# A hand-written schedule of side work, with its slot numbers changed

## The chip, the cores and the metric

One core of a Trainium2 chip runs the whole program. The time is the device time of one execution in microseconds (us), from a few executions of the same program; the median is given. The work is spread over five engines, each with its own queue of instructions that it takes in order: PE (TensorE, matrix products), DVE (VectorE), ACT (ScalarE), POOL (GpSimd) and SP (SyncE, which here only issues DMAs). They meet through semaphores.

## The reference

The kernel computes a four-stage block on X of 4 x 2048 x 256 (float32), 16 heads of 16 channels:

```python
x = x + attention_a(layernorm(x))   # causal softmax(q k' / 4) v, then o_proj
x = x + ffn(layernorm(x))           # r = sigmoid(xr W_r); k = relu(xk W_k)^2; r * (k W_v)
x = x + attention_b(layernorm(x))   # k = decayed scan of x W_k', normed; q = k one row later
                                    # v = mix of v and v one row later, normed; causal softmax
x = x + ffn(layernorm(x))
```

In the ffn, xr and xk mix each row with the row before it by mu_r and mu_k. The causal scores of 4 batch elements, 2 attentions, 16 heads and 2048 x 2048 positions are by far most of the work.

## The kernel before

**The main stream.** There are 8 attentions (A and B, batch elements 0 to 3), in the order A0, A1, B0, B1, A2, A3, B2, B3. Each has 4 groups of 4 heads, so there are 32 head groups, numbered 0 to 31. A head group is cut into 68 slots (`NG`): the queries go in four chunks of 512, which take slots 0 to 4, 5 to 17, 18 to 38 and 39 to 67. At each slot PE computes the scores of the slot 3 ahead (8 matmuls of 512 columns, L860), ACT takes their exp (L816), POOL masks the diagonal ones (L719, two slots ahead of their use), and at about every second slot PE multiplies the probabilities of two slots by the values (L1067, 8 matmuls). The products of a chunk pile up in PSUM bank 6 or 7, in turn. When a chunk ends (slots 4, 17, 38, 67), DVE's `take` (L1411 to L1425) transposes it out of its bank and divides by the denominators.

**The side stream.** The layer norms, projections and ffns are cut into 64 jobs, one for each 512 rows: `P` (norm and q, k, v projections for an A attention), `MA` (o_proj, residual, ffn, norm, projections, scan and norms for a B attention) and `MB` (output projection, residual, ffn). A job's start slot comes from `job_list`; the tables `T_P`, `T_M` and `T_B` say how many slots after it each step stands. All engines write out their own part of a step at that slot, behind the main stream's work of the same slot. No engine looks ahead: the tables are the order of all five queues. An `MA` or `MB` job starts 4 slots ahead of a head group (`FRONT` = -4), so its offset 42 is slot 38 of the group; the jobs cover groups 4 to 27 with these tables (MA on 4 to 11 and 20 to 27, MB on 12 to 19, where a P job starts at slot 29 as well). The last MB jobs have a table of their own, `T_END`.

The steps of an MA job: `o0`, `o1` output projection (PE) and residual (DVE, L1262), then a layer norm (DVE, L1141 to L1150); `t0`, `t1` transposes of the normed rows (PE, L872), copied out by DVE (L1156); `diff` (POOL, L668) and `shift` (DVE, L1273); `k0`, `k1`, `r0`, `r1`, `f0`, `f1` the ffn; a second layer norm; `bt0`, `bt1` transposes again (L872, L1156); `bk`, `bv` projections; `w`, `u`, `vt` values; `len` the norms of keys and values (DVE, L1322 to L1348); `split` the keys cut into three bfloat16 parts (DVE, L1352 to L1173), `low` the last part (POOL, L643), `vb` the normed values (POOL, L697), `store` (SP). A P job's are `ln`, `t`, `u0` to `u3` (ACT, DVE and POOL cut each into three parts), `v`, `n` and `flag`.

**The banks.** A side step has no bank of its own. While one of banks 6 and 7 collects a query chunk's products, all side steps on PE use the other one, one after another; PE waits until the step before has been emptied (semaphores `part_emptied6`, `part_emptied7`). When the next chunk starts, that other bank becomes the collecting one, so the first product of a chunk (slots 6, 19, 40 and the next group's 1) waits for the last side step of the chunk before.

Of the kernel before, what the change touches and what calls it, by code (L numbers as in the profile page):

```python
# [12 lines left out]
P = 128  # L13
# [70 lines left out]
FRONT = -AHEAD - 1  # L84
# [19 lines left out]
class Job:  # L104
# [4 lines left out]
    def __init__(self, kind, b, c, att, t0, off=None):  # L109
# [3 lines left out]

T_P = {"load": -10, "ln": 0, "t0": 6, "t1": 8, "u0": 14, "u1": 16, "u2": 18, "u3": 20, "v0": 22, "v1": 24, "n0": 27,
       "n1": 29, "flag": 32, "store": 4, "end": 35}
T_M = {"load": -10, "o0": 0, "o1": 2, "t0": 12, "t1": 14, "diff": 14, "shift": 16, "k0": 18, "k1": 20, "r0": 26,
       "r1": 28, "f0": 30, "f1": 32, "out": 34}
T_B = {"bt0": 38, "bt1": 40, "bk0": 47, "bk1": 49, "bv0": 51, "bv1": 53, "w": 54, "u": 56, "vt0": 58, "vt1": 60,  # L120
       "len": 62, "split": 91, "vb": 70, "low": 94, "store": 98}
T_END = {"load": -10, "o0": 0, "o1": 2, "t0": 9, "t1": 11, "diff": 11, "shift": 13, "k0": 16, "k1": 18, "r0": 20,
         "r1": 22, "f0": 25, "f1": 27, "out": 30}
PE_PARTS = {"P": ("t0", "t1", "u0", "u1", "u2", "u3", "v0", "v1", "n0", "n1", "flag"),
# [1 line left out]
PE_PARTS["MA"] = PE_PARTS["MB"] + ("bt0", "bt1", "bk0", "bk1", "bv0", "bv1", "vt0", "vt1")  # L126
OFFSETS = {"P": T_P, "MA": {**T_M, **T_B}, "MB": T_M}


def job_list():  # L130
    def start(k, c):
        return (k * NHG + c) * NG

    jobs = [Job("P", 0, c, 0, -90 + 14 * c) for c in range(NCH)]
    for c in range(NCH):
        jobs.append(Job("P", 1, c, 1, start(0, c) + 2))
    for k, b in ((1, 0), (2, 1), (5, 2), (6, 3)):
        jobs += [Job("MA", b, c, k + 1, start(k, c) + FRONT) for c in range(NCH)]
    for k, b in ((3, 0), (4, 1)):
        for c in range(NCH):  # L140
            jobs.append(Job("MB", b, c, k, start(k, c) + FRONT))
            jobs.append(Job("P", b + 2, c, k + 1, start(k, c) + 29))
    jobs += [Job("MB", 2, c, 7, start(7, c) + FRONT if c < 3 else start(7, 2) + 32, T_END) for c in range(NCH)]

    jobs += [Job("MB", 3, c, 7, start(7, 3) + (16, 37, 58, 82)[c], T_END) for c in range(NCH)]
    jobs.sort(key=lambda j: j.t0)
    return jobs


JOBS = job_list()  # L150
FIRST_SLOT = -110
W_FIRST = (WQ, WK, WV)
# [54 lines left out]
def number(kinds, what, of=lambda j: 1):  # L207
    n = 0
    for j in JOBS:
        if j.kind in kinds:  # L210
# [13 lines left out]
               for _ in range(4 if j.kind == "P" else 2)]  # L224
NPARTS = 4
LN_ORDER = sorted((j.t0 + off, i, name) for i, j in enumerate(JOBS)
                  for name, off in {"P": (("ln", 0),), "MA": (("ln", 2), ("lnb", 32)), "MB": (("ln", 2),)}[j.kind])
for _n, (_, _i, _name) in enumerate(LN_ORDER):
    JOBS[_i].at[_name] = _n
JOB = {(j.kind, j.b, j.c): j for j in JOBS}  # L230
# [1233 lines left out]
```

## Time and profile before

| | |
|---|---|
| median of 3 runs | 3227.62 us (3222.3 to 3229.63) |
| the profiled execution's own time | 3227.62 us |
| its span, first to last instruction | 3224.8 us |
| PE busy | 2912.8 us, 90% |
| ACT busy | 2244.8 us, 70% |
| DVE busy | 1450.5 us, 45% |
| POOL busy | 845.2 us, 26% |
| mean granted PE clock | 0.958 |

The page lists the busy time of each engine, the busy share in 40 slices, the chain of work that ended last, the costliest lines, and what each engine waited for. A timeline names the instructions in order of time; behind a row stands the idle time of the engine before it and who ended it. An engine that is not the bottleneck may idle for free, so the waits of PE are those to read first. The head groups begin at 95 us; group 6 runs from about 611 to 703 us.

### The profile page before, as it was taken

The numbers are of one execution on the slowest core, as the hardware profiler recorded it, in microseconds if no ns is written. First come the engines' busy times: TensorE is split into PE (matmuls) and PEld (weight loads), VectorE is DVE, ScalarE is ACT, GpSimd is POOL, SyncE is SP. The second block draws the span as 40 slices with busy tenths as digits, with TensorE's granted clock in tenths as the row PEclk, the third lists the DMA queues.
The fourth block names the chain that finished last, engine by engine and source line by source line (L and its number), as shares of the span: only waits on it lengthen the run. The fifth ranks groups of instructions, "written<-read, shape, count | busy, mean of one in ns | idle before, by whom it ended". The sixth has DMA issues, their size and how long they took to land.

```text
span 3224.8 us, 99628 instructions
## 1 busy us (share of the span) xinstructions
PE 2912.8 (90%) x42980; PEld 1313.0 (41%) x42980; DVE 1450.5 (45%) x3534; ACT 2244.8 (70%) x2487; POOL 845.2 (26%) x1278
## 2 busy tenths in 40 slices
PE   6899999999999799997999999999999979999797
PEld 3344334444444344443444444444444434433343
DVE  5322235555455554434344334554555554422434
ACT  2688877777777477773777777777777746777462
POOL 3222223332323132221222222232333312311111
PEclk9999999999999799998999999999999989999898
DMA  4222222222322123222322222222222211222111
GB/s 134 87 83 72 79 58 73 65 71 61 81 60 63 43 63 100 75 71 60 92 76 69 77 85 86 62 71 66 61 71 69 70 51 49 69 63 81 39 57 39
DMA packets 229838, 225.61 MB, mean 70 GB/s; under 512 B 33221, under 2 KB 212933, under 8 KB 229320
## 3 DMA queue, kind: packets, MB, share of 16 engines
q1 hardware_dynamic: 228504, 217.47, 23.5%
q8 instruction: 379, 6.21, 0.8%
q14 instruction: 139, 1.14, 0.1%
q10 hardware_dynamic: 816, 0.79, 0.1%
HBM read 146.80 MB, written 71.32 MB: 68 GB/s over the span
## 4 chain that ended last, share of the span: by engine, by line
PE 71%; DVE 17%; issue 6%; ACT 2%; POOL 2%; DMA 1%; SPq 1%; DVEq 0%; ACTq 0%; POOLq 0%
PE ps L860 44%; PE ps L1067 23%; DVE xn L1150 3%; PE ps L872 3%; DVE ln_st L1141 3%; DVE pmax L1369 2%; ACT probs L816 2%; DVE nw_u L1131 1%; DVE nw_u L1133 1%; DVE nw_y L1135 1%; POOL buf_a L668 1%; POOL probs L719 1%; DVE ln_mv L1144 1%; DVE o_blk L1411 1%; DVE x_buf L1262 1%
## 5 line engine op out<-in xcount | busy, mean ns | idle before, releaser
L816 ACT ACTIVATE probs<-ps 128x1024 f32<-128x1024 f32 x2176 | 2090.8, 1054 | 667.5 <-PE ps L860 665.2
L860 PE MATMUL ps<-q_st,k_st 99*32 99x256 bf16 (+3 forms) x20480 | 1268.8, 351 | 43.3 <-issue 24.1
L1067 PE MATMUL ps<-probs,v_st 128*17 128x512 f32 (+3 forms) x10240 | 1183.6, 537 | 74.1 <-DVE o_blk L1411 37.9
L860 PEld LDWEIGHTS ps<-q_st,k_st 99*32 99x32 bf16 x20480 | 568.4, 97 | 844.6 <-issue 506.8
L719 POOL TENSOR_SCALAR_AFFINE_SELECT probs<-probs 128x256 f32<-128x256 f32 (+1 forms) x896 | 416.3, 483 | 1255.3 <-ACT probs L816 1246.4
L1067 PEld LDWEIGHTS ps<-probs,v_st 128*17 128x17 f32 x10240 | 290.6, 99 | 338.4 <-issue 77.3
L860 PE MATMUL ps<-xT,wT 128*32 128x512 f32 x2048 | 244.9, 594 | 1.3 <-DVE rest L1168 1.3
L1411 DVE STREAM_TRANSPOSE o_blk<-ps 128x512 f32<-128x512 f32 x128 | 90.8, 709 | 330.3 <-PE ps L1067 330.1
L643 POOL TENSOR_TENSOR parts<-rest,parts 128x512 bf16<-128x512 f32 x96 | 120.8, 1258 | 335.9 <-DVE parts L1173 335.9
L872 PE MATMUL ps<-ident,xn 128*128 128x128 f32 x512 | 93.8, 312 | 96.7 <-DVE xn L1150 70.6
L1262 DVE TENSOR_TENSOR x_buf<-x_buf,ps 128x512 f32<-128x512 f32 x64 | 44.0, 687 | 287.9 <-PE ps L860 287.4
L668 POOL TENSOR_TENSOR buf_a<-xf 128x512 f32<-128x512 f32 x64 | 79.5, 1243 | 333.2 <-DVE xf L1156 317.7
L1286 DVE SCALAR_TENSOR_TENSOR buf_v<-buf_v,ps 128x512 f32<-128x512 f32 x64 | 44.0, 688 | 271.9 <-PE ps L860 271.9
L872 PEld LDWEIGHTS ps<-ident,xn 128*128 128x128 f32 x512 | 60.8, 155 | 181.2 <-DVE xn L1150 117.8
L860 PE MATMUL ps<-buf_k,wT 128*32 128x512 f32 x1024 | 125.3, 610 | 8.4 <-DVE buf_k L1273 8.4
L860 PE MATMUL ps<-wT,o_in 128*32 128x256 f32 x2048 | 129.0, 391 | 3.8 <-issue 3.6
L860 PE MATMUL ps<-wT,buf_u 128*32 128x256 f32 x2048 | 122.2, 379 | 3.4 <-issue 3.4
L860 PE MATMUL ps<-wT,buf_a 128*32 128x256 f32 x2048 | 121.8, 379 | 0.6 <-issue 0.5
L780 ACT ACTIVATE buf_u<-ps 128x512 f32<-128x512 f32 x64 | 38.2, 597 | 119.2 <-PE ps L860 119.2
L987 PE MATMUL ps<-k_st,q_st 99*128 99x512 bf16 (+3 forms) x160 | 65.4, 523 | 56.7 <-issue 49.1
L860 PEld LDWEIGHTS ps<-xT,wT 128*32 128x32 f32 x2048 | 66.8, 109 | 110.7 <-issue 98.8
L1168 DVE TENSOR_TENSOR rest<-ps,parts 128x512 f32<-128x512 f32 x64 | 44.1, 689 | 146.1 <-ACT parts L766 146.0
(136 smaller groups left out, 2171.5 us busy)
## 6 DMA issues: line engine op xcount, KB each, us to landing
part_a<-parts SPq DMA_DIRECT2D x192, 128.0 KB
x_buf<-in_L_attn_a_X SPq DMA_DIRECT2D x32, 512.0 KB, 4.5
q_st<-part_a SPq DMA_DIRECT2D x128, 128.0 KB
o_chan<-o_out SPq DMA_DIRECT2D x64, 256.0 KB, 2.4
o_in<-o_chan SPq DMA_DIRECT2D x64, 256.0 KB, 4.6
q_st<-part_b SPq DMA_DIRECT2D x128, 128.0 KB
k_st<-part_a SPq DMA_DIRECT2D x64, 192.0 KB, 3.0
part_b<-parts SPq DMA_DIRECT2D x96, 128.0 KB
```

Of the source, the lines that this page charges most:

```text
L643: pool.tensor_tensor(parts[:, u % NPARTS, 2, :], rest[:, u % 2, :], parts[:, u % NPARTS, 1, :], ALU.subtract).then_inc(s_low, 1)
L668: pool.tensor_tensor(buf_a[:, kt, :], xf[:, kt, 1:CH + 1], xf[:, kt, 0:CH], ALU.subtract).then_inc(s_diff, 1)
L719: last = pool.affine_select(out=o, in_=o, compare_op=ALU.is_ge, fill=0.0, base=0, pattern=[[0, o.shape[1]], [1, P]], channel_multiplier=-1)
L816: nc.scalar.activation(probs[:, g % NP_BUF, :], ps[:, bk:bk + 2, :].rearrange("p a n -> p (a n)"), ACT.Exp, scale=SCALE[ATT[g // (NHG * NG ...
L860: last = pe.matmul(o[c:c + 32], kt[:, c:c + 32], q, **how)
L872: last = pe.transpose(ps[:, part.bank, tb * P:(tb + 1) * P], src[:, tb, kt * P:(kt + 1) * P], ident[:, :])
L987: last = pe.matmul(o[:, 0:w], qq[:, qb * P:(qb + 1) * P], kk[:, bk * CH:bk * CH + w], start=True, stop=True)
L1067: last = pe.matmul(ps[32 * j:32 * j + VW, bank, q0:q0 + w], v_st[:, k % 2, kb, hg * HG + j, :], p, start=(kb == 0), stop=(kb >= TB * qc), ...
L1141: step(nc.vector.bn_stats(ln_st[:, tb, :], x[:, tb, :]))
L1150: last = nc.vector.tensor_scalar(xn[:, tb, :], x[:, tb, :], ln_mv[:, tb, 0:1], nw_y[:, tb:tb + 1], ALU.subtract, ALU.mult)
L1262: nc.vector.tensor_tensor(half(x, i), half(x, i), ps[:, part.bank, :], ALU.add).then_inc(s_side[part.bank], 1)
L1411: nc.vector.transpose(o_blk[:, sg % 2, :], ps[:, 6 + sg % 2, :]).then_inc(s_o, 1)
```

## The change

The numbers in the three tables change, with three that depend on them: the start of the P jobs for batch element 1 (from 2 slots behind a group's start to 19 ahead of it), and the place of the second layer norm in the count of norms.

```diff
-T_P = {"load": -10, "ln": 0, "t0": 6, "t1": 8, "u0": 14, "u1": 16, "u2": 18, "u3": 20, "v0": 22, "v1": 24, "n0": 27,
-       "n1": 29, "flag": 32, "store": 4, "end": 35}
-T_M = {"load": -10, "o0": 0, "o1": 2, "t0": 12, "t1": 14, "diff": 14, "shift": 16, "k0": 18, "k1": 20, "r0": 26,
-       "r1": 28, "f0": 30, "f1": 32, "out": 34}
-T_B = {"bt0": 38, "bt1": 40, "bk0": 47, "bk1": 49, "bv0": 51, "bv1": 53, "w": 54, "u": 56, "vt0": 58, "vt1": 60,
-       "len": 62, "split": 91, "vb": 70, "low": 94, "store": 98}
+T_P = {"load": -10, "ln": 0, "t0": 7, "t1": 9, "u0": 11, "u1": 13, "u2": 15, "u3": 17, "v0": 19, "v1": 21, "n0": 24,
+       "n1": 26, "flag": 29, "store": 4, "end": 32}
+T_M = {"load": -10, "o0": 0, "o1": 2, "t0": 13, "t1": 15, "diff": 15, "shift": 17, "k0": 20, "k1": 22, "r0": 24,
+       "r1": 26, "f0": 28, "f1": 30, "out": 33}
+T_B = {"bt0": 40, "bt1": 42, "bk0": 44, "bk1": 46, "bv0": 48, "bv1": 50, "w": 51, "u": 53, "vt0": 55, "vt1": 57,
+       "len": 60, "split": 62, "vb": 66, "low": 68, "store": 72}
...
-        jobs.append(Job("P", 1, c, 1, start(0, c) + 2))
+        jobs.append(Job("P", 1, c, 1, start(0, c) + FRONT - T_P["u2"]))
...
-                  for name, off in {"P": (("ln", 0),), "MA": (("ln", 2), ("lnb", 32)), "MB": (("ln", 2),)}[j.kind])
+                  for name, off in {"P": (("ln", 0),), "MA": (("ln", 2), ("lnb", 30)), "MB": (("ln", 2),)}[j.kind])
```

What this does to the queues is seen in the order of the instructions. First DVE around slot 38 of an MA group: `xT` is where the transposes `bt0` and `bt1` are copied to, `o_blk` to `o_out` are the take of the third query chunk, `kT` is the scan of `bk0`. Before:

```order
L1150 TENSOR_SCALAR xn<-x_buf,ln_mv,nw_y 128x256 x4
L1156 COPY xT<-ps 128x512 x2
L1411 STREAM_TRANSPOSE o_blk<-ps 128x512
L1414 TENSOR_SCALAR den<-o_blk 128x16
L1416 RECIPROCAL rec<-den 128x16
L1418 TENSOR_TENSOR o_norm<-o_blk,rec 128x16x16
L1425 STREAM_TRANSPOSE o_out<-o_norm 128x512
L1302 SCALAR_TENSOR_TENSOR kT<-decay,k_last,ps 128x512
```

And now:

```order
L1150 TENSOR_SCALAR xn<-x_buf,ln_mv,nw_y 128x256 x4
L1156 COPY xT<-ps 128x512
L1411 STREAM_TRANSPOSE o_blk<-ps 128x512
L1414 TENSOR_SCALAR den<-o_blk 128x16
L1416 RECIPROCAL rec<-den 128x16
L1418 TENSOR_TENSOR o_norm<-o_blk,rec 128x16x16
L1425 STREAM_TRANSPOSE o_out<-o_norm 128x512
L1156 COPY xT<-ps 128x512
L1302 SCALAR_TENSOR_TENSOR kT<-decay,k_last,ps 128x512
```

The second copy, which empties the bank of `bt1`, now stands behind the take. (L1425 is there in every second head group only.)

Second, DVE at the end of an MA group, from the last steps of `len` to the residual of the next job's `o0` (`x_buf`). Before:

```order
L1337 TENSOR_TENSOR v_fac<-nw_y,v_scale 128x64
L1342 TENSOR_TENSOR nw_v<-nw_y,k_scale 128x64
L1348 TENSOR_TENSOR k_blk<-k_blk,nw_v 128x1024
L1262 TENSOR_TENSOR x_buf<-x_buf,ps 128x512
```

And now:

```order
L1348 TENSOR_TENSOR k_blk<-k_blk,nw_v 128x1024
L1352 STREAM_TRANSPOSE kT<-k_blk 128x512 x2
L1358 CAST parts<-kT 128x512
L1171 TENSOR_TENSOR rest<-kT,parts 128x512
L1173 CAST parts<-rest 128x512
L1358 CAST parts<-kT 128x512
L1171 TENSOR_TENSOR rest<-kT,parts 128x512
L1173 CAST parts<-rest 128x512
L1262 TENSOR_TENSOR x_buf<-x_buf,ps 128x512
```

The eight instructions of the split, which stood some 30 slots later, are now between `len` and the residual that empties the bank of `o0`.

Third, PE at the border of the second and third query chunk; `buf_k` is the input of `k0` and `k1`, L1067 the products, and the waits are shown. Now:

```order
L860 MATMUL ps<-buf_k,wT 32x512 [waits o_taken,part_emptied6,x_k_ready]
L860 MATMUL ps<-buf_k,wT 32x512 x7
L860 MATMUL ps<-q_st,k_st 32x512 [waits probs]
L860 MATMUL ps<-q_st,k_st 32x512 x7
L1067 MATMUL ps<-probs,v_st 17x512 [waits o_taken,part_emptied6,probs]
L1067 MATMUL ps<-probs,v_st 17x512 x3
```

Before, two slots of scores stood ahead of that product and no side step between them and it:

```order
L1067 MATMUL ps<-probs,v_st 17x256 [waits probs_masked]
L1067 MATMUL ps<-probs,v_st 17x256 x3
L860 MATMUL ps<-q_st,k_st 32x512 [waits probs]
L860 MATMUL ps<-q_st,k_st 32x512 x7
L860 MATMUL ps<-q_st,k_st 32x512 [waits probs]
L860 MATMUL ps<-q_st,k_st 32x512 x7
L1067 MATMUL ps<-probs,v_st 17x512 [waits o_taken,part_emptied6,probs]
L1067 MATMUL ps<-probs,v_st 17x512 x3
```

So `k1` now stands one slot ahead of the first product of a chunk, in the bank that this product needs.

## Rows read from the trace of the kernel before

**Rows 1.** The page's first part: busy us, share of the span, instructions.

```profile
PE 2912.8 (90%) x42980; PEld 1313.0 (41%) x42980; DVE 1450.5 (45%) x3534; ACT 2244.8 (70%) x2487; POOL 845.2 (26%) x1278
```

**Rows 2.** Waits of PE, 416 to 1100 us: total us, times, longest.

```profile
PE ps L872 <- DVE xn L1150: 18.7, 7, 2.7
```

**Rows 3.** Waits of PE, 1200 to 1982 us.

```profile
PE ps L872 <- DVE xn L1150: 12.6, 7, 1.8
```

**Rows 4.** Timeline of PE, group 6, slots 34 to 40: start, us, work, [idle before].

```profile
659.53 0.66 PE L872 MATMUL ps<-ident,xn 128*128 128x128 f32 x4 [2.67 <-DVE xn L1150]
...
664.72 1.04 PE L860 MATMUL ps<-q_st,k_st 99*32 99x512 bf16 x16
665.59 1.03 PE L1067 MATMUL ps<-probs,v_st 128*17 128x512 f32 x8
```

**Rows 5.** Timeline of DVE, the same slots.

```profile
653.18 1.41 DVE L1141 BATCH_NORM_STATS2 ln_st<-x_buf 128x6 f32<-128x256 f32 x4
...
664.97 0.72 DVE L1411 STREAM_TRANSPOSE o_blk<-ps 128x512 f32<-128x512 f32 x1 [1.62 <-PE ps L1067]
...
666.22 0.43 DVE L1418 TENSOR_TENSOR o_norm<-o_blk,rec 128x256 f32<-128x256 f32 x1
```

**Rows 6.** Timelines of DVE, then PE, group 1, around slot 19.

```profile
205.31 0.71 DVE L1411 STREAM_TRANSPOSE o_blk<-ps 128x512 f32<-128x512 f32 x1
...
207.86 0.65 DVE L1168 TENSOR_TENSOR rest<-ps,parts 128x512 f32<-128x512 f32 x1
...
208.61 1.05 PE L1067 MATMUL ps<-probs,v_st 128*17 128x512 f32 x8 [1.40 <-ACT probs L816]
```

**Rows 7.** Timelines of ACT, then PE, group 6, at `bv0`.

```profile
677.64 0.59 ACT L800 COPY vT<-ps 128x512 f32<-128x512 f32 x1 [0.79 <-PE ps L860]
...
677.38 0.65 PE L860 MATMUL ps<-q_st,k_st 99*32 99x512 bf16 x8
```

**Rows 8.** Timelines of POOL, then PE, group 6, slots 10 to 16.

```profile
625.90 1.48 POOL L668 TENSOR_TENSOR buf_a<-xf 128x512 f32<-128x512 f32 x1 [1.29 <-DVE xf L1156]
627.34 4.13 POOL L719 TENSOR_SCALAR_AFFINE_SELECT probs<-probs 128x256 f32<-128x256 f32 x7
...
628.60 1.05 PE L1067 MATMUL ps<-probs,v_st 128*17 128x512 f32 x8 [0.79 <-POOL probs L719]
629.47 1.90 PE L860 MATMUL ps<-buf_k,wT 128*32 128x512 f32 x16
631.19 1.05 PE L860 MATMUL ps<-q_st,k_st 99*32 99x512 bf16 x16
```

**Rows 9.** Timelines of DVE, then PE, group 8, slots 64 to 66.

```profile
883.39 1.22 DVE L1348 TENSOR_TENSOR k_blk<-k_blk,nw_v 128x1024 f32<-128x1024 f32 x1
884.65 0.69 DVE L1262 TENSOR_TENSOR x_buf<-x_buf,ps 128x512 f32<-128x512 f32 x1
...
885.44 1.93 PE L860 MATMUL ps<-wT,o_in 128*32 128x256 f32 x32 [0.96 <-issue]
```

**Rows 10.** Timelines of DVE, PE and POOL, group 6, slots 64 to 66.

```profile
699.55 0.69 DVE L1262 TENSOR_TENSOR x_buf<-x_buf,ps 128x512 f32<-128x512 f32 x1
...
701.15 1.91 PE L860 MATMUL ps<-wT,o_in 128*32 128x256 f32 x32
...
701.55 1.94 POOL L697 TENSOR_TENSOR v_st<-buf_v,v_fac 128x1024 f32<-128x1024 f32 x1
```

**Rows 11.** Timelines of DVE, then POOL, group 6, the split of the job before.

```profile
637.35 1.30 DVE L1352 STREAM_TRANSPOSE kT<-k_blk 128x512 f32<-128x512 f32 x2
...
640.67 1.53 DVE L1171 TENSOR_TENSOR rest<-kT,parts 128x512 f32<-128x512 f32 x1
642.24 0.43 DVE L1173 CAST parts<-rest 128x512 bf16<-128x512 f32 x1
...
640.38 1.28 POOL L643 TENSOR_TENSOR parts<-rest,parts 128x512 bf16<-128x512 f32 x1 [3.78 <-DVE parts L1173]
```

**Rows 12.** Timeline of PE, group 0, slot 8.

```profile
116.02 1.09 PE L872 MATMUL ps<-ident,xn 128*128 128x128 f32 x4 [10.30 <-DVE o_blk L1411]
```

## The prediction

> **What bounds the kernel now.** I read the page first: PE is busy 90% of the span, the next engine, ACT, 70% [rows 1]. So PE is the pace, and what a reordering can win or lose is PE's idle time: 3224.8 - 2912.8 = 312 us. Then I listed what PE waited for, over the whole span and for stretches of it. Of the places that the tables can move, one stands out: the transposes of normed rows (L872) wait for the layer norm, 7 times 2.67 us in 416 to 1100 us [rows 2], 7 times 1.8 us where MB and P jobs run [rows 3]. The timeline gives the place: `bt0`, slot 34, with the norm on DVE from 653.18 to 659.5 us [rows 4, 5]. Four stalls of about 40 us, where row maxima are computed, are outside the change.
>
> The second thing to see is how a side step gives its bank back. In group 1 (A0) a projection stands at slot 18, the take of the chunk is ahead of DVE's share of it, and the first product of the next chunk starts 0.10 us after that share ends (207.86 + 0.65, 208.61), after an idle time of 1.40 us [rows 6]. The view names ACT as the releaser; ACT had long been done, and the order of the queues says that it is the bank. The third is the end of each MA group: in group 8, `o1` starts 0.10 us after DVE has emptied the bank of `o0` (884.65 + 0.69, 885.44), with PE idle 0.96 us, and DVE was late because `len` ended at 884.61 [rows 9]. In group 6 PE comes to `o1` 0.81 us later than it could (699.55 + 0.69 + 0.10 = 700.34 against 701.15) [rows 10].
>
> **The change part by part.** The units: 16 score matmuls take PE 0.87 us (664.72 to 665.59) [rows 4], the 8 of one slot 0.43, 8 products 0.87 as well, so slots go by at 0.87 each; a side projection takes 1.72 (629.47 to 631.19) [rows 8]; four transposes 0.59.
>
> *Norms get more room.* `bt0` goes from 6 to 10 slots after its norm is written out (offsets 32 to 38, now 30 to 40), a P job's `t0` from 6 to 7 with nothing of the ffn ahead of it. The norm needs 6.35 us [rows 4, 5] and the residual ahead of it some 1.4; ten slots less the short diagonal ones are 8.5. These waits go: 7 x 2.67 = 18.7 us [rows 2], the same again in groups 20 to 26, 12.6 us [rows 3], and one of 1.8 each in groups 11 and 27: 53.7 us. Bounds: 45 to 54.
>
> *`bt1` and `t1` now at slot 38, behind the take.* Slot 40 holds the first product of the last chunk, which needs that bank. From the end of the product of slot 38 (664.72), PE has 0.59 of transposes and 0.87 of scores to do: ready at +1.46 us. DVE starts the take at +0.25 (664.97) and ends it at +1.93 (666.22 + 0.43), or about +2.63 in every second head group, where one more transpose of 0.7 is in it [rows 5]; the copy reads 128x512 from PSUM as L1262 does, 0.69 us [rows 9], and 0.10 more pass before the product [rows 6]: +2.72 or +3.42. Stall 1.26 or 1.96, on average 1.6. It comes in all 24 groups that have an MA or a P job with MB (4 to 27): 38 us. Before, `bt1` was at 36 and the P job's `t1` at 37, both copied ahead of the take. Bounds: half of it (19), should PE come to the product later than I have it, and 45.
>
> *`k1` now at slot 18*, one slot ahead of the first product of the third chunk. ACT's copy of such a step ends at 677.64 + 0.59 = 678.23, the product would start at 677.38 + 0.43 = 677.81 [rows 7], so with 0.10 it waits 0.5 us, 24 times: 12 us. Bounds: 0, and 36 if one exp of 1.02 us stands ahead each time.
>
> *The masks of slots 13 to 17.* POOL's `diff` holds up a series of seven masks (627.34, 4.13 us), PE waits 0.79, then `k0` covers the rest with its 1.72 us [rows 8]. Now `diff` stands one mask later, its second half starting about 0.2 us later, and `k0` comes only after the product of slot 16. That product is due at about 630.0 and has its masks (5 of 0.59 after 627.55) at 630.6. Less wait at slot 14, more at 16: net 0.3 to 0.7 us, I take 0.5, 24 times: 12 us. Bounds: -8 and 24.
>
> *`len`, `split` and the residual.* All of the chain from `vt1` on moves 3 slots ahead (60 to 57), 2.6 us of PE's time. But the eight instructions of the split, 637.35 to 642.67 = 5.3 us [rows 11], now stand between `len` and the residual that frees the bank of `o0`. Net the bank comes 2.7 us later. Where PE waited for it already (group 8's case, 8 of the 14 ordinary ends of groups with `len`) all of that is stall; in 5 with group 6's slack of 0.8 it is 1.9; in one, which has over 2 us of slack, 0.4: 8 x 2.7 + 5 x 1.9 + 0.4 = 31.5 us. The two ends with row maxima hide it in a stall of 37 us. At its old place the split cost PE nothing. Bounds: 4.4 us of split alone (twice 0.43, 0.69, 0.43 and 1.30 of transposes) gives 19; the rival below gives 57.
>
> *The start.* The P job of batch 1's first rows goes to 19 slots ahead of slot 0. Its norm, on DVE behind the flags, and two transposes, copies and three projections now stand ahead of the first scores: 6.35 + 0.6 + 0.8 + 3 x 1.72 = about 13 us later. In group 0 that takes away the idle 10.30 us [rows 12] and work of 2 x 0.59 + 3 x 1.72 = 6.3. In groups 0 to 3 the wait of 1.40 [rows 6] goes, and the steps `v0` and `n0` bring one of 0.5 and one of 1.9 (behind the take of slot 4): +4. Sum 13 - 16.6 + 4 = 0. Bounds: -8 and +8; the new order among the first four P jobs is in them.
>
> Earlier `vb`, `low` and `store` on POOL and SP: what is behind them are masks due one to three us later, while PE stands at `o1` anyway. I take 0.
>
> Sum: -53.7 + 38 + 12 + 12 + 31.5 + 0 = +40 us. The profiled execution is the median itself, 3227.62 us, 2.8 us of it outside the span; so 3227.6 + 40 = 3268 us.
>
> **The rivals.** *Lock between DVE and POOL (slower still).* The multiply of the keys (L1348, 1.22 us, two inputs from SBUF [rows 9]) starts within 0.2 us of the moment at which `v_fac` is ready; `vb` on POOL (1.94 us [rows 10]) waits for the same `v_fac`, and now it stands there at that moment, where it used to stand two masks later. In the split, the subtraction that began 0.29 us into POOL's 1.28 took 1.53 us instead of 0.69, and ended 0.54 after POOL [rows 11]. If `vb` gets in first, DVE is 1.8 us later at 13 of the 14 ends and at the last too: +25 us, 3293 us. For it: that row; against it: DVE may be first, and then nothing is lost.
>
> The Trainium skill (SBUF — State Buffer, section "SBUF: two separate sides") states that a DVE operation with two SBUF inputs and a POOL operation that reads SBUF lock each other out for a whole instruction, the first to start going first. The row of 1.53 us [rows 11] agrees with it; by that rule, with `vb` first, the sum would be the 3293 us above.
>
> *The new waits cost nothing (faster).* PE keeps scores three slots ahead and ACT is busy 70% [rows 1]. If ACT and not PE were the pace between slots 14 and 45, the waits at 16, 19 and 40 (12 + 12 + 38 = 62 us) would be paid out of time in which PE would wait for exp anyway. It decides if ACT shows no idle time there: then -53.7 + 31.5 = -22, 3205 us. Against it: ACT itself idles, for PE, 0.79 us ahead of its copy [rows 7], and 70% busy leaves it no claim to the pace.
>
> *They come at half (about even).* If the wait behind the take is half of what I have (19 instead of 38) and the masks and `k1` together cost 0.5 us less a group, 40 - 19 - 12 = +9, and with the split at its lower bound (19 instead of 31.5) -4: 3223 to 3237 us.
>
> *The new table does not do what it says*: excluded by the order of the queues, which shows all three moves.
>
> **How the numbers follow.** Forecast, 3250 to 3283: 0.5. Lock, 3283 to 3310: 0.17. Half, 3221 to 3250: 0.2, of which 0.08 within 0.2% (6.5 us, about what a measurement of this kernel tells from no change). Waits at no cost, or a gain that I don't see, below 3221: 0.13. So faster 0.13, same 0.08, slower 0.79. The range for 8 in 10 is 3225 to 3298.
>
> **What would show it.** Right: no wait of L872 for `xn` at `bt0`; a wait of 1.2 and 1.9 us in turn ahead of a product (L1067) at slot 40, right after DVE's copy to `xT`; one of 0.5 at slot 19; about 3.5 us of idle time ahead of `o1` in groups 7 to 9 with DVE in L1173 until then; the first exp at about 108 us instead of 95. PE's busy time stays at 2913 us. Wrong: waits for the norm that stay, `o1` that starts at once, or products at slot 40 without a gap. If L1348 takes 3 us, the lock is there. If group 6, now 92 us long (611 to 703), comes out shorter, the whole sum has the wrong sign.

## The result: 1.8% slower

The changed kernel takes 3286.06 us (median of 4 runs, 3281.07 to 3289.05) where the one before takes 3228.62 in the same comparison; the ratio is 1.0178, with a 95% interval of 1.0157 to 1.0199. The profiled execution spans 3279.1 us against 3224.8, which is 54.3 more. Forecast were 40 more, on the same side.

The page of the changed kernel, its first part, shows that no engine's work grew by that much; PE's busy time [rows 1] is 18 us longer, ACT's is shorter:

```profile
PE 2930.8 (89%) x42980; PEld 1340.3 (41%) x42980; DVE 1459.7 (45%) x3534; ACT 2236.7 (68%) x2487; POOL 866.4 (26%) x1278
```

The stretches from the first exp of group 4 to that of group 28 say where it lies. This is one stretch of the kernel before (its length, then busy us of PE, weight loads, DVE, ACT and POOL, the granted clock, DMA share and GB/s):

```profile
416.30:2760.00 2343.70, 2149.36 (x31955) 972.13 (x31959) 1143.92 (x2719) 1674.98 (x1840) 653.06 (x947) 0.97 0.24 69
```

and this the same one of the changed kernel:

```profile
418.10:2814.50 2396.40, 2167.27 (x31956) 1007.62 (x31951) 1149.82 (x2721) 1668.88 (x1840) 674.70 (x947) 0.96 0.23 67
```

Everything ahead of group 4 costs 418.1 - 416.3 = 1.8 us, groups 4 to 27 cost 2396.4 - 2343.7 = 52.7, the rest nothing. Of the 52.7, PE's idle time is (2396.40 - 2167.27) - (2343.70 - 2149.36) = 34.8 and its busy time 17.9.

What PE waited for in that stretch, changed kernel (us in total, times, longest):

```profile
PE ps L860 <- issue: 58.8, 24, 3.9
PE ps L1067 <- POOL probs L719: 36.7, 51, 1.7
PE ps L1067 <- DVE o_blk L1411: 35.3, 22, 2.1
PE ps L1067 <- ACT probs L816: 33.9, 26, 1.9
```

The wait of L872 for `xn`, 53.7 us before by the forecast's count from [rows 2, 3], is not there any more. In its place stand waits of the products for masks (POOL) and for "ACT", which is the releaser's wrong name for a bank, as it was in [rows 6], and a wait of 3.9 us with no releaser. Summed by the slot at which they stand, over groups 4 to 27 (gaps in PE's stream over 0.12 us, counted in the timeline; the expectations further down call slots 6, 14, 16 and 19 of this table 5, 13, 15 and 18):

| place | before | after |
|---|---|---|
| `bt0` or `t0`, slots 33 to 35 | 53.8 | 0 |
| product of slot 40 | 0 | 30.0 |
| product of slot 19 | 0 | 7.9 |
| products of slots 14 and 16 (masks) | 16.6 | 10.2 + 20.6 |
| slot 6, behind take and norm | 41.8 | 39.2 |
| ends of the groups | 78.7 | 123.8 |

**The copy behind the take.** DVE's timeline of the changed kernel in group 6; the row that answers to [rows 5]:

```profile
667.27 0.72 DVE L1411 STREAM_TRANSPOSE o_blk<-ps 128x512 f32<-128x512 f32 x1 [1.62 <-PE ps L1067]
...
668.52 0.42 DVE L1418 TENSOR_TENSOR o_norm<-o_blk,rec 128x256 f32<-128x256 f32 x1
668.86 0.68 DVE L1156 COPY xT<-ps 128x512 f32<-128x512 f32 x1
```

and PE's, first of group 6, then of group 7, where the take has one transpose more:

```profile
667.72 1.05 PE L860 MATMUL ps<-q_st,k_st 99*32 99x512 bf16 x16
669.65 1.05 PE L1067 MATMUL ps<-probs,v_st 128*17 128x512 f32 x8 [0.89 <-ACT probs L816]
...
764.10 1.05 PE L860 MATMUL ps<-q_st,k_st 99*32 99x512 bf16 x16
766.75 1.05 PE L1067 MATMUL ps<-probs,v_st 128*17 128x512 f32 x8 [1.61 <-ACT probs L816]
```

The product starts 0.11 us after the copy ends (668.86 + 0.68 = 669.54). It was due 0.87 after the scores ahead of it began, so it is 1.06 us late, and 1.78 in group 7. The idle time in brackets is 0.17 less than that each time: where the stream breaks, the overlap of neighbouring matmuls becomes visible as busy time. The stretch has 165 gaps of over 0.12 us now, where it had 101; by 0.17 us each that is an estimate of 11 of the 17.9 us. The clock makes 2 more (experiment 1 says how it is counted), and the rest has no cause shown.

**The masks and `k1`.** PE in group 6 of the changed kernel, at slots 14, 16 and 19:

```profile
632.76 1.05 PE L1067 MATMUL ps<-probs,v_st 128*17 128x512 f32 x8 [0.49 <-POOL probs L719]
633.63 1.05 PE L860 MATMUL ps<-q_st,k_st 99*32 99x512 bf16 x16
635.55 1.06 PE L1067 MATMUL ps<-probs,v_st 128*17 128x384 f32 x16 [0.87 <-POOL probs L719]
...
641.16 0.62 PE L860 MATMUL ps<-q_st,k_st 99*32 99x512 bf16 x8
642.11 1.05 PE L1067 MATMUL ps<-probs,v_st 128*17 128x512 f32 x8 [0.33 <-issue]
```

The product of slot 16 was due at 633.63 + 0.87 = 634.50 and is 1.05 us late; the one of slot 19 was due at 641.16 + 0.43 = 641.59 and is 0.52 late.

**The end of a group.** DVE in group 6 of the changed kernel:

```profile
699.13 2.93 DVE L1348 TENSOR_TENSOR k_blk<-k_blk,nw_v 128x1024 f32<-128x1024 f32 x1
702.10 1.31 DVE L1352 STREAM_TRANSPOSE kT<-k_blk 128x512 f32<-128x512 f32 x2
...
705.42 1.52 DVE L1171 TENSOR_TENSOR rest<-kT,parts 128x512 f32<-128x512 f32 x1
706.98 0.74 DVE L1173 CAST parts<-rest 128x512 bf16<-128x512 f32 x1
707.64 0.67 DVE L1262 TENSOR_TENSOR x_buf<-x_buf,ps 128x512 f32<-128x512 f32 x1
```

POOL at the same time:

```profile
699.05 1.94 POOL L697 TENSOR_TENSOR v_st<-buf_v,v_fac 128x1024 f32<-128x1024 f32 x1 [0.19 <-DVE v_fac L1337]
```

and PE:

```profile
699.78 1.91 PE L860 MATMUL ps<-wT,o_in 128*32 128x256 f32 x32
701.53 1.05 PE L860 MATMUL ps<-q_st,k_st 99*32 99x512 bf16 x16
703.46 1.06 PE L1067 MATMUL ps<-probs,v_st 128*17 128x384 f32 x16 [0.89 <-POOL probs L719]
708.41 1.93 PE L860 MATMUL ps<-wT,o_in 128*32 128x256 f32 x16 [3.89 <-issue]
```

`o1` waits until the residual has emptied the bank of `o0` (707.64 + 0.67, then 708.41), 3.89 us, against none in [rows 10] and 0.96 in [rows 9]. (The end of group 6 as a whole has 4.8 us of idle time instead of 1.9, as a wait of 1.89 us ahead of its last scores is gone.) The split is all that was expected. The multiply of the keys is new: 2.93 us instead of 1.22 [rows 9]. It starts 0.08 us after `vb` on POOL and ends 1.07 us after it, which is nearly its own 1.22. It is so at all 16 ends with `len`. Its 1.7 us are nearly all of what the forecast lacked here; the split itself takes 5.6 us instead of 5.3.

### The profile page after: what moved, and what is told of

It is laid out like the page before. It is cut to its first block, busy times and chain, and to the rows that moved or that the text cites. A ratio compares the mean times of both kernels' runs of the same rounds, so it can differ in the third digit from the quotient of the medians.

```text
span 3279.1 us, 99622 instructions
## 1 busy us (share of the span) xinstructions
PE 2930.8 (89%) x42980; PEld 1340.3 (41%) x42980; DVE 1459.7 (45%) x3534; ACT 2236.7 (68%) x2487; POOL 866.4 (26%) x1278
## 4 chain that ended last, share of the span: by engine, by line
PE 70%; DVE 11%; issue 8%; POOL 5%; ACT 4%; SPq 1%; DMA 1%; DVEq 0%; ACTq 0%; POOLq 0%
PE ps L860 44%; PE ps L1067 23%; ACT probs L816 4%; POOL probs L719 3%; DVE pmax L1369 2%; PE ps L872 2%; DVE ln_st L1141 1%; DVE xn L1150 1%; POOL buf_a L668 1%; DVE nw_u L1131 1%; DVE nw_u L1133 1%; DVE nw_y L1135 1%; DVE x_buf L1262 1%; DVE xf L1156 1%; DVE o_blk L1411 1%
## 5 line engine op out<-in xcount | busy, mean ns | idle before, releaser
L1067 PE MATMUL ps<-probs,v_st 128*17 128x512 f32 (+3 forms) x10240 | 1188.4, 534 | 133.6 <-ACT probs L816 39.9
L860 PE MATMUL ps<-q_st,k_st 99*32 99x512 bf16 (+3 forms) x20480 | 1272.7, 350 | 38.7 <-issue 21.6
L860 PEld LDWEIGHTS ps<-q_st,k_st 99*32 99x32 bf16 x20480 | 587.6, 96 | 819.3 <-issue 465.1
L719 POOL TENSOR_SCALAR_AFFINE_SELECT probs<-probs 128x256 f32<-128x256 f32 (+1 forms) x896 | 440.6, 510 | 1599.7 <-ACT probs L816 1579.2
L1067 PEld LDWEIGHTS ps<-probs,v_st 128*17 128x17 f32 x10240 | 288.9, 98 | 415.4 <-ACT probs L816 100.3
L860 PE MATMUL ps<-xT,wT 128*32 128x512 f32 x2048 | 251.6, 608 | 1.8 <-issue 1.8
L860 PE MATMUL ps<-wT,o_in 128*32 128x256 f32 x2048 | 144.8, 425 | 47.9 <-issue 47.9
L872 PE MATMUL ps<-ident,xn 128*128 128x128 f32 x512 | 87.3, 297 | 42.5 <-DVE xn L1150 29.9
L860 PEld LDWEIGHTS ps<-wT,o_in 128*32 128x32 f32 x2048 | 79.3, 122 | 108.0 <-issue 82.3
L766 ACT CAST parts<-ps 128x512 bf16<-128x512 f32 x64 | 37.5, 586 | 115.9 <-PE ps L860 115.9
```

The source lines that it names most:

```text
L719: last = pool.affine_select(out=o, in_=o, compare_op=ALU.is_ge, fill=0.0, base=0, pattern=[[0, o.shape[1]], [1, P]], channel_multiplier=-1)
L860: last = pe.matmul(o[c:c + 32], kt[:, c:c + 32], q, **how)
L872: last = pe.transpose(ps[:, part.bank, tb * P:(tb + 1) * P], src[:, tb, kt * P:(kt + 1) * P], ident[:, :])
L1067: last = pe.matmul(ps[32 * j:32 * j + VW, bank, q0:q0 + w], v_st[:, k % 2, kb, hg * HG + j, :], p, start=(kb == 0), stop=(kb >= TB * qc), ...
```

## The experiments

The first eight were run in two comparisons, the last two in a third, each with its own runs of the kernel before (3225.6, 3225.7 and 3228.2 us). Where an edit is to the changed kernel, its 3286 us is the base. That was measured only beside the 3228.6 us of the result, 3 us more than the kernel before took in the first two comparisons, so these differences may be 3 us too large: by the ratios, experiments 1 to 5 gave back 61, 32, 8, 5 and 33 us. The intervals of the third and fourth overlap with that of the changed kernel; what they show is in their traces more than in their times.

**1. The split back to its place.**

```diff
-       "len": 60, "split": 62, "vb": 66, "low": 68, "store": 72}
+       "len": 60, "split": 91, "vb": 66, "low": 94, "store": 98}
```

> The changed kernel with the split, the low parts and the store at their old places (offsets 91, 94, 98); all else as changed. Theory (the split stands between len and the residual that frees the bank of o0, so o1 waits): at the ends of the 14 ordinary groups with len the idle time of PE ahead of o1 (3.9 us in group 6) goes down to what it was, 0 to 1 us; idle time at the ends of groups, 124 us in groups 4 to 27, back to about 79; 3286 - 48 = 3238 us, between 3230 and 3248. Rival (the wait at o1 comes from the earlier vb and masks on POOL, which stay): no more than 15 us less, above 3270 us.

Measured: 3221.1 us, ratio to the kernel before 0.999 (0.9978 to 1.0002), 65 us less than the changed kernel. PE's waits, 420 to 2756 us; the group of 3.9 us waits is gone, that for masks is not:

```profile
PE ps L1067 <- POOL probs L719: 36.7, 52, 1.8
PE ps L1067 <- ACT probs L816: 33.7, 26, 1.9
...
PE ps L860 <- issue: 16.4, 11, 2.4
```

So the place of the split is the largest cause, and POOL's earlier `vb` by itself is not: the multiply of the keys still takes 2.93 us here, and PE does not wait for it. The time is below the expected range: idle time at the ends went from 123.8 to 82.2 us, as forecast, and the stretch of groups 4 to 27 got 24 us of busy time shorter as well. That is the clock. In the changed kernel the granted clock is at half (1.2 GHz) for 174 us of that stretch, with PE busy for 121 of them; here it is 116 and 73. With the work at half clock counted as taking twice its time, the 47 us fewer are 24 us (an estimate), which is what the busy time lost. The other executions agree: the mean clock of all is 0.964 here and 0.958 in the changed kernel. Of the changed kernel's sixteen half-clock stretches of 3.4 or 6.8 us, twelve begin during a wait at the end of a group or up to 1.6 us behind one; five short ones are left here. At the end of group 6 one begins at 706.1 us, inside the wait of 3.89 us. These stretches lie ahead of that wait, behind it and after it (same columns as in the result):

```profile
696.00:700.00 4.00, 4.00 (x85) 1.77 (x76) 3.73 (x10) 4.00 (x6) 1.81 (x3) 1.00 0.35 98
708.40:712.90 4.50, 4.49 (x52) 2.56 (x56) 0.69 (x1) 0.00 (x0) 1.07 (x2) 0.50 0.24 75
714.00:718.00 4.00, 4.00 (x76) 1.92 (x71) 3.52 (x19) 4.00 (x5) 2.17 (x5) 1.00 0.38 103
```

**2. The second copy ahead of the take.**

```diff
-T_B = {"bt0": 40, "bt1": 42,
+T_B = {"bt0": 39, "bt1": 41,
-T_P = {"load": -10, "ln": 0, "t0": 7, "t1": 9,
+T_P = {"load": -10, "ln": 0, "t0": 6, "t1": 8,
```

> The changed kernel with bt0, bt1 one slot earlier (39, 41) and the P jobs' t0, t1 too (6, 8), so that the second copy stands ahead of the take of slot 38. Theory (the copy behind the take holds the bank for the product of slot 40): the waits at slot 40 (0.89 and 1.61 us in turn, 30 us in 24 groups, and some 0.2 us each for a broken stream) go, the norm still has room: 3286 - 34 = 3252 us, between 3245 and 3262. Rival (the norm's room was used up, L872 waits again): the gain is less than 15 us, above 3271.

Measured: 3249.7 us (ratio 1.0078, 1.0054 to 1.0102), 36 less than the changed kernel. The waits at slot 40 are gone, none for the norm has come: one slot decides. The clock has no part in it: 171 us at half instead of 174.

**3. `vb` behind the low part on POOL.**

```diff
-       "len": 60, "split": 62, "vb": 66, "low": 68, "store": 72}
+       "len": 60, "split": 62, "vb": 70, "low": 68, "store": 72}
```

> The changed kernel with vb at its old offset 70, behind the low part and the masks on POOL, split as changed. Theory of the lock (vb on POOL gets in ahead of the multiply of the keys on DVE): L1348 has again 1.22 us, len ends 11.0 us after vt1 and not 12.45, and the 14 waits at o1 are 1.4 us shorter: 3286 - 20 = 3266 us, between 3258 and 3272. Rival (len is longer because the masks now fall on it): len keeps its 12.45 us, 3286 +- 5.

Measured: 3274.0 us (ratio 1.0153, 1.0125 to 1.018), 12 less than the changed kernel: between the two expectations. DVE in group 6:

```profile
702.56 1.23 DVE L1348 TENSOR_TENSOR k_blk<-k_blk,nw_v 128x1024 f32<-128x1024 f32 x1
...
705.15 0.84 DVE L1358 CAST parts<-kT 128x512 bf16<-128x512 f32 x1
...
707.29 2.15 DVE L1358 CAST parts<-kT 128x512 bf16<-128x512 f32 x1
709.47 1.52 DVE L1171 TENSOR_TENSOR rest<-kT,parts 128x512 f32<-128x512 f32 x1
```

and POOL:

```profile
702.78 1.27 POOL L719 TENSOR_SCALAR_AFFINE_SELECT probs<-probs 128x256 f32<-128x256 f32 x1 [0.51 <-ACT probs L816]
...
707.05 2.10 POOL L697 TENSOR_TENSOR v_st<-buf_v,v_fac 128x1024 f32<-128x1024 f32 x1
709.12 1.33 POOL L643 TENSOR_TENSOR parts<-rest,parts 128x512 bf16<-128x512 f32 x1
```

The multiply has its 1.23 us again, which settles that `vb` had stretched it. The masks collide with DVE as well, but here DVE is first: the mask at 702.78 starts 0.22 us behind the multiply and takes 1.27 us instead of 0.41: it ends 0.27 us after it, at all 16 ends. Where a mask is first, DVE pays: the cast at 705.15 begins 0.07 us behind one and takes 0.84 us. And `vb` now falls into the split, where a cast of 0.42 us that starts 0.24 behind it takes 2.15. The collision moved. In groups 8, 9, 20 and 21 it did not happen, and there the bank came back 2.4 us sooner than in the changed kernel, counted from the start of the multiply.

**4. The early start undone.**

```diff
-        jobs.append(Job("P", 1, c, 1, start(0, c) + FRONT - T_P["u2"]))
+        jobs.append(Job("P", 1, c, 1, start(0, c) + 2))
```

> The changed kernel with the P jobs of batch element 1 again 2 slots behind a group's start. Theory (the early start moves the idle time of 10.3 us from group 0 to ahead of the first scores, and was no gain): the first exp comes at about 91 us instead of 116, group 0 is 10 us longer, and the waits at slot 18 of groups 0 to 3 stay away because u1 is no longer at 18: 3278 us, between 3270 and 3286. Rival (the early start paid off, the trace's 20.7 us later start being the price of something else): above 3290.

Measured: 3276.2 us (ratio 1.0161, 1.0136 to 1.0187), 10 less. The first exp comes at 90.3 us instead of 116.2, group 4 at 407.8 instead of 418.1. In the changed kernel PE's row at the start is

```profile
102.59 1.97 PE L872 MATMUL ps<-ident,xn 128*128 128x128 f32 x8 [15.09 <-DVE xn L1150]
```

and DVE's

```profile
96.92 1.41 DVE L1141 BATCH_NORM_STATS2 ln_st<-x_buf 128x6 f32<-128x256 f32 x4 [8.95 <-DMA x_buf<-in_L_attn_a_X]
```

The hole of 10.30 us in group 0 [rows 12] had moved ahead of everything, and grown: the norm waited for its rows.

**5. The first part of `T_M` back.**

```diff
-T_M = {..., "t0": 13, "t1": 15, "diff": 15, "shift": 17, "k0": 20, "k1": 22, ...
+T_M = {..., "t0": 12, "t1": 14, "diff": 14, "shift": 16, "k0": 18, "k1": 20, ...
```

> The changed kernel with the first part of T_M as before (t0 12, t1 14, diff 14, shift 16, k0 18, k1 20), the rest as changed. Theory (k1 one slot ahead of a chunk's first product, and k0 no longer covering POOL's masks, cost PE the waits at slots 18 and 15): the waits at slot 18 (7.9 us in 24 groups) and at slot 15 (20.6 us) go with some 9 us of broken stream, the one at slot 13 is 6 us longer again: 3286 - 31 = 3255 us, between 3247 and 3264. Rival (the waits are the same wherever the steps stand, since POOL is late by itself): less than 12 us, above 3274.

Measured: 3249.9 us (ratio 1.0077, 1.0055 to 1.0099), 36 less than the changed kernel. The waits at slots 16 and 19 are gone and the one at slot 14 is back at 16.6 us. Here too the clock gave nothing: 178 us at half instead of 174.

**6. The room for the norm alone, in the kernel before.**

```diff
-       "r0": 26, "r1": 28, "f0": 30, "f1": 32,
+       "r0": 24, "r1": 26, "f0": 28, "f1": 30,
-T_B = {"bt0": 38, "bt1": 40,
+T_B = {"bt0": 39, "bt1": 41,
-"MA": (("ln", 2), ("lnb", 32))
+"MA": (("ln", 2), ("lnb", 30))
```

> The kernel before, with nothing changed but what gives the second norm more room: r0, r1, f0, f1 two slots earlier (24, 26, 28, 30), the norm with them, bt0 and bt1 one later (39, 41). Theory (the waits for the norm were worth 54 us of PE time and go at no price): 3226 - 58 = 3168 us, between 3160 and 3180, no wait of L872 for xn in groups 4 to 27. Rival (PE's idle time only moves, since ACT or the next wait takes its place): less than 25 us faster, above 3200.

Measured: 3152.95 us, ratio 0.9775 (0.9752 to 0.9798), 73 us less, which is more than the expected range had. The stretch of groups 4 to 27:

```profile
417.20:2686.50 2269.30, 2129.63 (x31955) 962.71 (x31959) 1128.11 (x2719) 1671.22 (x1840) 654.88 (x947) 0.97 0.25 71
```

Idle time is 139.7 us instead of 194.3, which is the norm's waits and 1 us more; busy time is 19.7 less. The second number is for the most part the granted clock again, at half for 123 us instead of 160, with PE busy for 80 of them instead of 116: 18 us. The mean clock of all executions is 0.964 here and 0.959 beside it in the kernel before. The kernel before shows it in three stretches around one such wait (same columns as above), ahead of, behind and after it; PE is at 1.2 GHz for the 3.4 us that follow 2.68 us of idling:

```profile
2031.00:2034.00 3.00, 0.59 (x6) 0.43 (x7) 2.25 (x7) 1.00 (x2) 1.58 (x4) 1.00 0.00 0
2034.30:2037.70 3.40, 3.40 (x30) 1.10 (x23) 0.49 (x1) 1.30 (x2) 0.64 (x1) 0.50 0.28 80
2038.00:2042.00 4.00, 4.00 (x70) 1.77 (x72) 2.11 (x5) 3.45 (x5) 0.00 (x0) 1.00 0.13 37
```

It did not follow every such wait: of the 14 waits of 2.7 us for the norm in these groups, 9 have the beginning of a half-clock stretch within 1 us of their end, on either side.

**7. All the good parts.** The changed kernel with the edits of 2, 4 and 5, and `split`, `vb`, `low`, `store` at 91, 70, 94, 98.

> The changed kernel with all that cost time put back: first part of T_M as before, bt 39 and 41, P jobs' t0, t1 at 6, 8, split, vb, low and store as before, P jobs of batch 1 at 2 behind a group's start. What stays of the change: room for the norm, bk to len three slots earlier, u to flag of P three slots earlier. Theory (the parts add up): the 58 us of the room alone, 5 from a shorter start, 3 to 5 from the waits at slot 18 in groups 0 to 3, 4 from an earlier len: 3226 - 71 = 3155 us, between 3145 and 3168. Rival (the parts that stay are worth nothing beyond the room): 3168 +- 4.

Measured: 3139.2 us, ratio 0.9739 (0.9712 to 0.9766). It gains 14 us on the sixth, as forecast for the parts that stay; the absolute number came out lower by what the sixth had gained beyond its forecast. It also shows that the parts add up: experiments 1, 2, 4 and 5 took 65 + 36 + 10 + 36 = 147 us off the changed kernel one by one, and this one, which has them together (with `vb` back as well), 147. By the ratios it is 131 one by one and 142 together.

**8. The rows of X loaded earlier.**

```diff
-T_P = {"load": -10,
+T_P = {"load": -25,
```

> The same, with the rows of X of each P job loaded 25 slots ahead instead of 10. Theory (the idle 10.3 us in group 0 is a late load, which the queue of SP reaches only after it has waited for the first stores): the hole in group 0 goes, 10 to 13 us less than the same kernel without it: 3143 us, between 3138 and 3150. Rival (the hole is the norm on DVE, which is late whatever the load): no difference, within 4 us.

Measured: 3136.5 us (0.9702 to 0.9752), no difference that the intervals tell, and PE's hole in group 0 is 8.36 us, where the seventh has 7.82. The rival was right about the time and wrong about the reason: SP's own timeline shows the load at 100.05 us, behind the loads of a chunk, which wait for stores:

```profile
97.74 2.27 SPq L501 DMA_DIRECT2D k_st<-part_a  x3
100.05 0.43 SPq L425 DMA_DIRECT2D x_buf<-in_L_attn_a_X  x1
```

**9. Loaded earlier still.**

```diff
-T_P = {"load": -25,
+T_P = {"load": -40,
```

> As e8_and_earlier_load, with the rows of X of the P jobs loaded 40 slots ahead, so that the load for group 0's P job stands on SP's queue ahead of the last stores and of the chunk loads that wait for them (in the run with 25 it was issued at 100.05 us, behind two chunk loads). Theory (the hole of 8.4 us in group 0 is that load's place in SP's queue): DVE starts the norm by 91 us, the hole is under 1 us, 3136 - 10 = 3126 us, between 3120 and 3132. Rival (the hole is the norm itself): 3136 +- 4.

Measured: 3128.1 us, ratio 0.969 (0.9673 to 0.9706). The load goes out at 86.95 us:

```profile
86.95 0.43 SPq L425 DMA_DIRECT2D x_buf<-in_L_attn_a_X  x1
87.42 8.12 SPq L439 DMA_DIRECT2D part_a<-parts  x12
```

and PE no longer waits for these transposes:

```profile
101.64 0.66 PE L872 MATMUL ps<-ident,xn 128*128 128x128 f32 x4
```

Group 0 took 75.4 us instead of 84.9 (the norm starts at 93.5 us, where 91 was expected). The hole was the load's place on a queue that waits in order.

**10. The residual behind the take.**

```diff
-T_M = {"load": -10, "o0": 0, "o1": 2, ...
+T_M = {"load": -10, "o0": 1, "o1": 3, ...
-"MA": (("ln", 2), ("lnb", 30)), "MB": (("ln", 2),)
+"MA": (("ln", 3), ("lnb", 30)), "MB": (("ln", 3),)
```

> As e9_load_40_ahead, with the MA and MB jobs' o0 and o1 (and the norm behind them) one slot later, offsets 1 and 3, so that DVE takes the last chunk (slot 67) ahead of the norm and not behind its 6 us. Theory: the wait of 1.72 us at slot 5 (41 us in groups 4 to 27) goes, and a wait of 0.4 to 0.9 us comes at slot 1, whose product needs the bank of o1, now one slot ahead of it and behind the take: net 20 to 30 us less than e9, about 3100 us. Rival (the wait at slot 1 is as long as the one it replaces, since the take now stands ahead of the residual as it did at slot 38): less than 10 us gained, above 3115.

Measured: 3103.1 us, ratio 0.9607 (0.9585 to 0.9629), 25 less than the ninth. The waits at slot 6, 40.7 us in the ninth, are gone; the ends of groups, with slot 1, have 14.7 us more. PE in group 6 has this in place of the wait at slot 6, 0.70 us at slot 1:

```profile
571.79 1.05 PE L1067 MATMUL ps<-probs,v_st 128*17 128x512 f32 x8 [0.70 <-issue]
```

This version is 3.9% faster than the kernel before and 5.6% faster than the changed one, with the same instructions.

## Why the prediction was right in its side, and where its steps were off

It forecast +40 and the time rose by 57 (54 in the profiled span). The time lies in the wide range of 3225 to 3298, but 3 us above the 3250 to 3283 that had half of the chance, in the band of the lock rival. The steps in turn:

- *Norm, -53.7.* The waits went, all of them. The step left out what follows a wait: with the clock and the broken stream the room is worth 73 us (experiment 6).
- *Copy behind the take, +38.* Late by 1.06 and 1.78 us, forecast 1.26 and 1.96: 34 us. In group 6, some 0.1 us of the difference is that the rows overlap (the copy starts at 668.86, when L1418 has 0.08 us to go), and 0.1 that PE begins `bt1` 0.54 us after the product of slot 38, where the forecast had 0.43. Experiment 2 confirms cause and size (-36).
- *`k1`, +12.* 0.52 us in group 6, forecast 0.5.
- *Masks, +12.* Slot 14 has 0.3 us less wait and slot 16 has 1.05 us: about 0.75 a group, 18 us, forecast 0.5. With `k1`, experiment 5 gives 36 us (33 by the ratios), of which these two are 30.
- *End of the group, +31.5.* Here the forecast fell short most. Counted from the start of `vt1` (688.13 us before, 689.24 now, group 6), DVE frees the bank after 19.1 us instead of 12.1, 7.0 later, where the split's 5.3 were counted; the 1.7 more are about the size of the collision of `vb` with L1348, named as a rival and given 0.17. PE's part of the stretch grew by 3.0 us instead of 2.6. So the waits grew by 45 us, not 31.5. Experiment 1 took off 65 us (61 by the ratios), 24 of them by the clock.
- *Start, 0.* It is +1.8. But two errors cancelled in it: the first exp came 20.7 us later, not 13, because the norm waited 9 us for a load, a queue that the step never looked at; and groups 0 to 3 got 19 us shorter where 12 to 13 were expected.
- *What no step had:* the granted clock. Between the kernel before and the changed one it did little, 2 us of work (PE is busy at half clock for 116 and for 121 us of groups 4 to 27), because as many long waits went as came. It made 18 us in experiment 6 and 24 in experiment 1. In experiments 2 and 5, which removed the shorter waits at slots 40, 16 and 19, the time at half clock hardly moved.
- *PE's busy time stays at 2913 us.* It did not; it is 2931, and the broken stream is most of that.

The waits as measured, -54 + 34 + 12 + 18 + 45 + 2, add up to the 57 us. That they do so without a word on the clock is luck: what it gave back with the norm's waits (18 us) it took with those at `o1` (24 us).

The rival "the new waits cost nothing" fell: experiments 2 and 5 each gave back over 30 us. The lock rival was right in its mechanism, and its 3293 us are nearer to 3286 than the forecast's 3268. The Trainium skill (SBUF — State Buffer, section "SBUF: two separate sides") has it that a DVE operation with two SBUF inputs and a POOL operation that reads SBUF share a pair of ports, and that whichever starts first holds the pair for its whole instruction. The multiply of 2.93 us, started 0.08 us behind POOL's 1.94, agrees, and so does the mask of 1.27 us, started 0.22 us behind the multiply. The cast of 2.15 us in experiment 3 has one input. The same section of the Trainium skill puts the lock on DVE operations in a two-port mode as well; whether this cast runs in one no run here shows.

What stays open: why some waits of 2.7 us go with 3.4 us at half clock and others of the same length do not. It wasn't tried by itself. That the long waits bring the clock down is read from where the half-clock stretches lie and from two experiments that removed such waits; no run changed the clock alone.

## What to carry to other kernels

In a schedule of numbered slots, look at what each step stands behind on its engine and at which bank or buffer it hands back, then at who is the next to want that: one slot (`bt1` at 38 or 37) was worth over 30 us and one block of eight instructions at the wrong border over 60. Two engines that one semaphore releases at the same moment can hold each other up, and then it matters which of them comes first. A change that mixes gains and losses should be taken apart. This one held a gain of 73 us that its other parts hid. And a wait of PE can cost more than its length where the clock falls with it: removing those of 2.7 us for the norm and of up to 3.9 at `o1` gave 18 and 24 us on top, removing shorter ones at slots 16, 19 and 40 gave 3 us or less.

## What the hardware showed that was not expected

- DVE and POOL hold each other up for whole instructions, whichever is second: a multiply of 1.22 us took 2.93 behind a POOL multiply of 1.94, a cast of 0.42 took 2.15 behind one of 2.10 and 0.84 behind a mask, and a mask of 0.41 took 1.27 behind the multiply, which kept its 1.23.
- The clock falls to 1.2 GHz for 3.4 or 6.8 us around single waits: at 9 of 14 waits of 2.7 us for the norm, beginning up to 0.7 us before the end of the wait or up to 0.9 us behind it. Without the norm's waits the time at half clock fell from 160 to 123 us in 2300.
- A broken stream costs about 0.17 us beyond the idle time that the timeline prints for it.
